# Two-layer graph attention on one core: input held in SBUF, matmul transposes at both ends, a reordered second layer and one more subtraction on GpSimd

## The chip, the cores and the metric

The kernel runs on one core of a Trainium2 chip. The time is the device time of one execution in microseconds (us); a profiled execution also has a span, from its first to its last instruction. The core's engines are TensorE (PE; its weight loads are PEld), VectorE (DVE), ScalarE (ACT), GpSimd (POOL) and SyncE (SP), which here issues every DMA.

## The reference

For each of 32 graphs of 256 nodes with 256 channels, two attention layers follow one another, each with a residual sum and a normalisation:

```python
x = layernorm(x + gnn0(x, adj, gamma, beta, w_qkv, w_out, b_out))   # 8 heads of 64
x = layernorm(x + gnn1(x, adj, Wq, Wk, Wv, Wo, bo))                 # 4 heads of 64
```

`gnn0` first normalises its input, with `gamma` and `beta`, and lets each node also see itself; `gnn1` does neither. In both, scores = q k^T / 8 for each head, set to a very large negative number where `adj` is false, then softmax, the product with v and an output projection with bias. Everything is float32 at input and output.

## The kernel before, in words

**Precision.** Each float32 matrix product is made of three float16 matmuls on a high half and a low half: ScalarE writes the high half (a copy to float16), and the low half is the difference between the value and the high half, made by VectorE or GpSimd. Weights are split so once, in "pieces" (`split_weights`, L896 and L1026), after being loaded into a part of `mid` (graphs 20 to 31) that is not used for graphs until later.

**Order.** Every engine runs the same list of iterations, one for each graph (`over_graphs`, L238): iterations -3 to 3 are written out, then a loop of two graphs a turn, then eight more written out around the change of layer, again a loop, and the last ones written out. The order of the work within an iteration is written by hand for each engine in its own function `iteration` (SP L561, POOL L739, ACT L906, DVE L1096, PE L1277). Engines meet only at semaphores, and each queue runs in order. An iteration `it` handles graph g = `Graph(it, 0)` and pieces of its neighbours, and a pair is two heads:

- TensorE: `scores` of the pairs of g, `transpose_even` (turns the even head's probabilities by matmuls against the identity), `values` of pairs of the graph before, and `works`: the projections of the next graph (QK chunks, one for each pair; V) and the output product (OUT) of graph g-2, from the lists `LAYER0` and `LAYER1` (L67 to L71). Two PSUM banks `work_ps` are shared in turns, so a chunk starts only when the one two before it has been read (`work_read`). In the second layer the order is: both pairs' scores, transposes of pair 1 of g-1, QK 0, values of pair 0 of g-1, QK 1, transposes of pair 0 of g, V, values of pair 1 of g-1, OUT.
- ScalarE: the exponentials (L861), all high halves (`high_part` L771, `odd_high` L838, `even_high` L829, `split_attention` L810, `split_input` L796) and the two normalisations (`apply_norm`, L791).
- VectorE: `mask_pair` (L1057) masks the scores and finds their extremes; `low_part` (L975), `odd_low` (L1049) and `even_low` (L1041) make low halves; `residual` (L990) adds the output product to `x_res`; then the statistics, `invert_sums` and `normalise_pair` (L1082).
- GpSimd: the masks from `adj` (L697), low halves of the attention output (L673), of the input (L664) and of those odd heads that `POOL_ODD` lists (L689; pairs 1 and 3 in the first layer, pair 0 in the second), the small chain of the normalisations (`normaliser`, L634) and `add_bias` (L724), which writes `x_res`.
- SyncE's queue: loads of `x` for the input (`x_in`, L461) and again for the residual (`x_res`, L478), of `adj` (L469); DMA transposes of the odd heads (`transpose_odd`, L514), of the attention output (L500) and of the split input (`hT`, L486); and `store` (L540), which copies the result of the first layer from `y_out` to `mid`, and that of the second to `out`.

**Start and end.** Graph 0 goes the same way as all others: statistics on VectorE, the small chain on GpSimd, normalisation on ScalarE, `affine` on GpSimd (L651), split, DMA transpose, then the first QK chunk. The last graph does so too: split, DMA transpose, output product, statistics, normalisation on ScalarE, store.

## Time and profile before

| what | value |
|---|---|
| time, median of 3 runs (lowest to highest) | 956.04 us (954.75 to 958.4) |
| the profiled execution: its own time, its span | 956.81 us, 953.8 us |
| TensorE busy | 896.6 us (94%), 11776 matmuls |
| VectorE busy | 868.5 us (91%) |
| ScalarE busy | 841.6 us (88%) |
| GpSimd busy | 735.5 us (77%) |
| DMA moved | 142.8 MB, mean 150 GB/s |
| granted TensorE clock, mean | 0.99 |

The page gives for each engine the time in which it had an instruction running. Matmuls overlap, so TensorE's busy time is no measure of how close it is to its limit; for it, starts of consecutive groups are compared. The chain that ended last covers only the last 3 us here, so the tables by stretch and the timelines are the views of most use.

### The profile page before, as it was taken

The page shows a single profiled execution, that of the slowest core. Times are in us where ns is not written, and L with a number is a line of the kernel's source. Part 1 is how long each engine was busy: PE and PEld are TensorE (multiplying, and loading weights), DVE is VectorE, ACT ScalarE, POOL GpSimd, SP SyncE. Part 2 cuts the span into 40 slices and gives each one's busy share as a digit, 9 for nine tenths or more (in the row PEclk, how much of TensorE's full clock was granted, in tenths as well). Part 3 has the DMA queues.
Part 4 walks back from the last instruction along what each step waited for, and adds up shares of the span by engine and source line. Part 5 has one row for each costly group of instructions (what it writes and reads, how often), then busy time and mean ns, then how long its engine had stood idle before and what let it go on. Part 6 is the DMA issues. An engine that isn't in the chain of part 4 may idle for free. (4 is left out here: it accounts for less than half of the span.)

```text
span 953.8 us, 36881 instructions
## 1 busy us (share of the span) xinstructions
PE 896.6 (94%) x11776; PEld 714.9 (75%) x11776; DVE 868.5 (91%) x2954; ACT 841.6 (88%) x1803; POOL 735.5 (77%) x875
## 2 busy tenths in 40 slices
PE   3899999999999999999999999999999999999984
PEld 2577767777777777777777777788788888888773
DVE  3999989999999999999999998989999999999993
ACT  4799989999998999999899998989899999999883
POOL 6567777777887777787777776687888888888864
PEclk9999999999999999999999999999999999999997
DMA  7469777777777777777777788788776767676873
GB/s 208 86 139 162 158 151 157 157 157 168 159 155 161 156 160 155 167 164 152 165 159 153 158 155 151 137 161 137 128 151 134 151 135 150 139 147 141 150 124 91
DMA packets 458805, 142.82 MB, mean 150 GB/s; under 512 B 425216, under 2 KB 454400, under 8 KB 458752
## 3 DMA queue, kind: packets, MB, share of 16 engines
q1 hardware_dynamic: 458752, 142.14, 73.2%
q8 instruction: 29, 0.48, 0.2%
q14 instruction: 24, 0.20, 0.1%
HBM read 24.64 MB, written 8.39 MB: 35 GB/s over the span
## 5 line engine op out<-in xcount | busy, mean ns | idle before, releaser
L861 ACT ACTIVATE prob<-score_ps,low_max 128x256 f32<-128x256 f32 x768 | 312.7, 477 | 40.8 <-DVE low_max L1068 39.4
L1068 DVE CUSTOM_DVE_ANT_0 score_ps<-score_ps,mask 128x256 f32<-128x256 f32 x768 | 302.3, 456 | 12.1 <-issue 7.8
L1148 PE MATMUL work_ps<-hT,w_hi 128*128 128x256 f16 x1536 | 263.6, 275 | 16.2 <-DMA hT<-h_split 15.6
L1148 PE MATMUL work_ps<-hT,w_lo 128*128 128x256 f16 x768 | 211.0, 275 | 0.0
L678 POOL TENSOR_TENSOR attn_split<-attn,attn_split 128x512 f16<-128x512 f32 x96 | 115.5, 1203 | 73.3 <-ACT attn_split L818 72.0
L1148 PEld LDWEIGHTS work_ps<-hT,w_hi 128*128 128x128 f16 x1536 | 144.8, 99 | 32.5 <-issue 15.8
L694 POOL TENSOR_TENSOR prob_split<-prob,prob_split 128x512 f16<-128x512 f32 x96 | 111.7, 1164 | 53.1 <-ACT prob_split L845 53.0
L1148 PE MATMUL work_ps<-wo_hi,attnT 128*128 128x256 f16 x768 | 138.6, 275 | 7.4 <-DMA attnT<-attn_split 7.4
L980 DVE SCALAR_TENSOR_TENSOR qk_lo<-work_ps,qk_hi 128x512 f16<-128x512 f32 x192 | 130.4, 679 | 5.2 <-ACT qk_hi L783 5.1
L1148 PE MATMUL work_ps<-w_hi,hT 128*128 128x512 f16 (+1 forms) x512 | 133.8, 326 | 0.0
L845 ACT ACTIVATE prob_split<-prob 128x512 f16<-128x512 f32 x192 | 122.3, 637 | 5.0
L705 POOL TENSOR_SCALAR mask<-adj_in 128x512 f32<-128x512 uint8 x64 | 123.3, 1927 | 0.0
L783 ACT ACTIVATE qk_hi<-work_ps 128x512 f16<-128x512 f32 x192 | 113.6, 592 | 10.4 <-PE work_ps L1148 8.9
L1237 PE MATMUL probT_ps<-ident,prob 128*128 128x128 f32 x640 | 104.7, 286 | 16.8 <-DVE probT_lo L1046 10.9
L1046 DVE TENSOR_TENSOR probT_lo<-probT_ps,probT_hi 128x512 f16<-128x512 f32 x160 | 109.2, 683 | 0.0
L1068 DVE DVE_READ_ACCUMULATOR2_ANT low_max<- 128x1 f32 x768 | 108.2, 141 | 0.0
L1222 PE MATMUL score_ps<-qk_hi 64*128 64x256 f16 x768 | 106.5, 274 | 1.5 <-ACT prob L861 1.5
L1237 PEld LDWEIGHTS probT_ps<-ident,prob 128*128 128x128 f32 x640 | 67.4, 141 | 53.0 <-issue 34.3
L836 ACT ACTIVATE probT_hi<-probT_ps 128x512 f16<-128x512 f32 x160 | 95.1, 594 | 12.4 <-PE probT_ps L1237 12.3
L1148 PE MATMUL work_ps<-wo_lo,attnT 128*128 128x256 f16 x384 | 105.6, 275 | 0.0
L1222 PE MATMUL score_ps<-qk_lo,qk_hi 64*128 64x256 f16 x768 | 104.9, 270 | 0.0
L1222 PE MATMUL score_ps<-qk_hi,qk_lo 64*128 64x256 f16 x768 | 104.8, 269 | 0.0
(74 smaller groups left out, 2534.6 us busy)
## 6 DMA issues: line engine op xcount, KB each, us to landing
x_in<-in_x SPq DMA_DIRECT2D x32, 256.0 KB, 2.9
x_res<-in_x SPq DMA_DIRECT2D x32, 256.0 KB, 3.0
mid<-y_out SPq DMA_DIRECT2D x32, 256.0 KB, 2.6
out<-y_out SPq DMA_DIRECT2D x32, 256.0 KB, 2.4
adj_in<-in_adj SPq DMA_DIRECT2D x64, 64.0 KB, 2.3
oddT<-prob_split SPq DMA_TRANSPOSE x192, 3.1
attnT<-attn_split SPq DMA_TRANSPOSE x96, 3.2
mid<-in_wqkv SPq DMA_DIRECT2D x4, 256.0 KB, 6.2
```

The source lines that it names most:

```text
L678: nc.gpsimd.tensor_tensor(attn_split[b][:, :, 1, :], attn[b][:, :, :], attn_split[b][:, :, 0, :], ALU.subtract).then_inc(attn_lo_done, 1)
L694: nc.gpsimd.tensor_tensor(prob_split[p % 2][:, 1], prob[p % 2][1][:, :, :], prob_split[p % 2][:, 0], ALU.subtract).then_inc(odd_lo_done[p ...
L705: nc.gpsimd.tensor_scalar(mask[g.par][:, :, :], adj_in[g.par][:, :, :], BIG, BIG, ALU.mult, ALU.subtract).then_inc(mask_raw if g.layer is ...
L783: e = nc.scalar.activation(qk_hi[:, qk_place(g, c.index), :], ps[:, :], ACT.Copy, scale=1 / WSCALE)
L845: nc.scalar.activation(prob_split[p % 2][:, 0], prob[p % 2][1][:, :, :], ACT.Copy).then_inc(odd_hi_done, 1)
L861: e = nc.scalar.activation(prob[p % 2][b][:, qt, :], score_ps[p % 2][b][:, qt * NODES:(qt + 1) * NODES], ACT.Exp, bias=low_max[:, p % 2, b ...
L980: e = nc.vector.scalar_tensor_tensor(out=qk_lo[:, qk_place(g, c.index), :], in0=ps[:, :], scalar=1 / WSCALE, in1=qk_hi[:, qk_place(g, c.in ...
L1046: nc.vector.tensor_tensor(probT_lo[p % 2][:, :, :], in_two(probT_ps), probT_hi[p % 2][:, :, :], ALU.subtract).then_inc(probT_lo_done, 1)
L1068: e = nc.vector.tensor_tensor_reduce(sc, sc, mask[g.par][:, qt, :], -SCALE, BIG, ALU.add, ALU.min, low_max[:, p % 2, b, qt:qt + 1])
L1148: m = nc.tensor.matmul(dst, a, b, start=n == 0, stop=n == len(mms) - 1)
L1222: m = nc.tensor.matmul(score_ps[p % 2][b][:, qt * NODES:(qt + 1) * NODES], q[rows, at, qt * P:(qt + 1) * P], k[rows, at, NODES:], start=n ...
L1237: m = nc.tensor.transpose(probT_ps[:, at:at + P], prob[p % 2][0][:, qt, kt * P:(kt + 1) * P], ident[:, :])
```

## The change

It has several parts, in one diff:

1. `x` is loaded straight into `mid`, where the residual and the statistics read it. The second load of `x` and the copy of the first layer's result into `mid` go; ScalarE writes that result into `mid` itself.
2. Graph 0 is normalised by VectorE alone (`first_input`), turned by four TensorE transposes (`turn_first`) and read from PSUM into `hT`, after 30 further TensorE transposes of the identity (`warm_up`) and with 8 more behind.
3. The last graph's attention output is turned by TensorE transposes too (`turn_last`), split from PSUM (`last_low`), and normalised by VectorE (`last_output`).
4. The weight pieces are split at other places (`split_after`).
5. In the second layer all engines get a new order, and pair 1 of each graph is divided by its sums in the same iteration as its values.
6. `POOL_ODD` gives GpSimd the odd head of pair 1 of the second layer as well.

```diff
+WARM_UP, WARM_AGAIN = 30, 8
-POOL_ODD = ((1, 3), (0,))
+POOL_ODD = ((1, 3), (0, 1))
...
+        split_after = {(-2, 2): pieces[:2], (-2, 3): pieces[2:V_PIECE], (-1, 1): pieces[V_PIECE:OUT_PIECE],
+                       (-1, 3): pieces[OUT_PIECE:OUT_PIECE + 2],
+                       **{(j, 3): pieces[OUT_PIECE + 2 + j:OUT_PIECE + 3 + j] for j in range(3)}}
...
             def load_input(g):
-                sp.dma_start(x_in[g.par][:, :, :], nodes_of(x, g)).then_inc(x_loaded[g.par], DMA)
+                sp.dma_start(mid_of(g), nodes_of(x, g)).then_inc(x_loaded[g.par], DMA)
-            def load_residual(g):
...
             def store(g):
+                if g is None or not g.live or g.layer is LAYER0:
+                    return
@@ sync: iteration @@
                 else:
                     p = 0
+                    if Graph(it, -1).layer is LAYER1:
+                        transpose_odd(*pairs_back(it, p + 1, 2))
+                    if last.layer is LAYER0:
+                        transpose_attention(last, 0)
                     load_adjacency(Graph(it, 2))
-                    load_residual(Graph(it, -1))
                     if Graph(it, -2).layer is LAYER1:
                         transpose_attention(Graph(it, -2), 0)
+                    transpose_odd(Graph(it, 0), p)
                     transpose_input(Graph(it, 2))
-                    transpose_odd(Graph(it, 0), p)
...
                     store(finished_graph(it))
-                    transpose_odd(Graph(it, 0), p + 1)
...
             load_input(Graph(iteration_of(0), 0))
+            load_input(Graph(iteration_of(0), 1))
@@ gpsimd: iteration @@
                 else:
+                    masks(it)
                     if Graph(it, -2).layer is LAYER1:
                         split_attention(Graph(it, -2), 0)
-                    masks(it)
+                    if last.layer is LAYER0:
+                        split_attention(last, 0)
                     split_input(after_next)
                     odd_low(Graph(it, 0), 0)
                     finish_statistics(finished_graph(it))
...
                     add_bias(last)
+                    odd_low(Graph(it, 0), 1)
@@ scalar: iteration @@
                 else:
                     p = 0
                     split_attentions(it, 0)
+                    high_parts(it, 2 * p - 1)
                     even_high(*pairs_back(it, p + 1, 2))
-                    high_parts(it, 2 * p - 1)
                     exponentials(Graph(it, 0), p, 0)
+                    split_input(Graph(it, 2))
+                    exponentials(Graph(it, 0), p, 1)
                     high_parts(it, 2 * p)
-                    exponentials(Graph(it, 0), p, 1)
                     odd_high(Graph(it, 0), p)
-                    split_input(Graph(it, 2))
                     high_parts(it, 2 * p + 1)
                     even_high(Graph(it, 0), p)
                     exponentials(Graph(it, 0), p + 1, 0)
                     exponentials(Graph(it, 0), p + 1, 1)
+                    high_parts(it, 2 * p + 2)
                     split_attentions(it, 1)
-                    high_parts(it, 2 * p + 2)
                     odd_high(Graph(it, 0), p + 1)
                     finish_output(finished_graph(it), (0, 1))
...
+            def first_input():
+                g, second = Graph(iteration_of(0), 0), Graph(iteration_of(0), 1)
+                partial_input_statistics(g)
+                mean_and_variance(x_norm, 1)
+                partial_input_statistics(second)
+                dve.wait_ge(x_norm.nmr_done, 1)
+                for t in range(NT):
+                    e = normalise_rows(normed, mid_of(g), x_norm, t)
...
+                nc.vector.tensor_tensor(scaled[:, :, :], normed[:, :, :], wide(gamma_b), ALU.mult).then_inc(x_scaled, 1)
+                dve.wait_ge(x_scaled, 1)
+                nc.vector.tensor_tensor(h_in[:, :, :], scaled[:, :, :], wide(beta_b), ALU.add).then_inc(h_ready, 1)
+                mean_and_variance(x_norm, 2)
+                dve.wait_ge(h_hi_done, 1)
+                nc.vector.tensor_tensor(hT[0][:, 1], in_two(probT_ps), hT[0][:, 0], ALU.subtract).then_inc(h_lo_done, 1)
+            def last_low(g):
+                for p in range(LAYER1.pairs):
+                    dve.wait_ge(last_hi_done, p + 1)
+                    nc.vector.tensor_tensor(last_attnT(g, 1, p), last_block(p), last_attnT(g, 0, p),
+                                            ALU.subtract).then_inc(last_lo_done, 1)
+            def last_output():
+                g = Graph(iteration_of(ALL - 1), 0)
...
+                for t in range(NT):
+                    e = normalise_rows(y_out[g.par], y[g.par], norm, t)
+                e.then_inc(last_finished, 1)
@@ vector: iteration @@
                 else:
                     p = 0
                     if Graph(it, -1).layer is LAYER1:
-                        normalise_pair(*pairs_back(it, p + 1, 4))
                         low_parts(it, 2 * p - 2)
                         odd_low(*pairs_back(it, p + 1, 2))
                     mask_pair(Graph(it, 0), p)
                     low_parts(it, 2 * p - 1)
+                    even_low(*pairs_back(it, p + 1, 2))
                     invert_sums(*pairs_back(it, p, 2))
-                    low_parts(it, 2 * p)
-                    even_low(*pairs_back(it, p + 1, 2))
                     output_statistics(it, 2 * p - 1)
                     normalise_pair(*pairs_back(it, p, 2))
+                    low_parts(it, 2 * p)
+                    odd_low(Graph(it, 0), p)
                     mask_pair(Graph(it, 0), p + 1)
                     low_parts(it, 2 * p + 1)
-                    odd_low(Graph(it, 0), p)
+                    even_low(Graph(it, 0), p)
                     invert_sums(*pairs_back(it, p + 1, 2))
-                    even_low(Graph(it, 0), p)
+                    normalise_pair(*pairs_back(it, p + 1, 2))
@@ tensor: iteration @@
                     p = 0
                     scores(Graph(it, 0), p)
+                    transpose_even(*pairs_back(it, p + 1, 2))
+                    values(*pairs_back(it, p, 2))
+                    works(it, 2 * p)
+                    works(it, 2 * p + 1)
                     scores(Graph(it, 0), p + 1)
-                    transpose_even(*pairs_back(it, p + 1, 2))
-                    works(it, 2 * p)
-                    values(*pairs_back(it, p, 2))
-                    works(it, 2 * p + 1)
                     transpose_even(Graph(it, 0), p)
+                    values(*pairs_back(it, p + 1, 2))
                     works(it, 2 * p + 2)
-                    values(*pairs_back(it, p + 1, 2))
                     works(it, 2 * p + 3)
...
             pe.wait_ge(constants, 6)
+            warm_up(WARM_UP)
+            turn_first()
+            warm_up(WARM_AGAIN)
```

## Rows read from the trace of the kernel before

**Rows 1.** Windows of one graph: first layer, second layer. Stretch, its length, busy us (instructions).

```profile
332.80:351.10 18.30, 18.30 (x243) 14.25 (x241) 17.45 (x62) 17.24 (x38) 14.59 (x19) 1.00 0.75 161
...
779.80:789.40 9.60, 9.41 (x130) 8.01 (x129) 9.18 (x32) 8.83 (x20) 8.34 (x10) 1.00 0.69 144
```

**Rows 2.** Timeline of TensorE in one graph of the second layer: start, us, what.

```profile
787.65 0.28 PE L1222 MATMUL score_ps<-qk_hi 64*128 64x256 f16 x2
...
789.06 0.66 PE L1237 MATMUL probT_ps<-ident,prob 128*128 128x128 f32 x4
...
789.56 0.38 PE L1148 MATMUL work_ps<-hT,w_hi 128*128 128x256 f16 x2
...
790.87 0.19 PE L1266 MATMUL value_ps<-v_hi,probT_hi 128*128 128x65 f16 x1
...
791.59 0.38 PE L1148 MATMUL work_ps<-hT,w_hi 128*128 128x256 f16 x2
...
793.25 0.66 PE L1237 MATMUL probT_ps<-ident,prob 128*128 128x128 f32 x4 [0.19 <-DVE probT_lo L1046]
```

**Rows 3.** Timeline of VectorE: two output sums, two graphs apart.

```profile
780.52 0.69 DVE L997 SCALAR_TENSOR_TENSOR y<-work_ps,x_res 128x512 f32<-128x512 f32 x1
...
799.74 0.69 DVE L997 SCALAR_TENSOR_TENSOR y<-work_ps,x_res 128x512 f32<-128x512 f32 x1
```

**Rows 4.** Groups by form, 700 to 890 us: VectorE's low half of an odd head.

```profile
L1054 DVE TENSOR_TENSOR prob_split<-prob,prob_split 128x512 f16<-128x512 f32 x20 | 13.6, 681 | 0.0
```

**Rows 5.** Timeline of VectorE after the change of layers: the same instruction.

```profile
640.59 1.60 DVE L1054 TENSOR_TENSOR prob_split<-prob,prob_split 128x512 f16<-128x512 f32 x1
```

**Rows 6.** Timeline of GpSimd, one graph of the second layer.

```profile
790.99 1.93 POOL L705 TENSOR_SCALAR mask<-adj_in 128x512 f32<-128x512 uint8 x1
...
793.93 1.16 POOL L669 TENSOR_TENSOR h_split<-mid,h_split 128x512 f16<-128x512 f16 x1 [1.01 <-ACT h_split L807]
...
795.05 1.16 POOL L694 TENSOR_TENSOR prob_split<-prob,prob_split 128x512 f16<-128x512 f32 x1
...
796.16 0.20 POOL L637 TENSOR_TENSOR y_stats_vpe<-y_stats_mv,eps_t 128x2 f32<-128x2 f32 x1
...
797.72 1.74 POOL L736 TENSOR_TENSOR x_res<-mid,bias 128x512 f32<-128x512 f32 x1
```

**Rows 7.** Groups by form, 200 to 550 us: GpSimd's bias addition in the first layer.

```profile
L736 POOL TENSOR_TENSOR x_res<-x_res,bias 128x512 f32<-128x512 f32 x19 | 24.2, 1272 | 0.0
```

**Rows 8.** Timelines of ScalarE and of the SyncE queue, second layer.

```profile
785.71 1.23 SPq L496 DMA_TRANSPOSE hT<-h_split  x1
...
796.02 0.63 ACT L787 ACTIVATE v_hi<-work_ps 128x512 f16<-128x512 f32 x1
```

**Rows 9.** DMA issues: KB each, median us from issue to landing.

```profile
mid<-in_wqkv SPq DMA_DIRECT2D x4, 256.0 KB, 6.2
...
hT<-h_split SPq DMA_TRANSPOSE x64, 3.2
```

**Rows 10.** Timeline of the start, all engines.

```profile
10.87 3.12 ACT L899 ACTIVATE w_hi<-mid 128x512 f16<-128x512 f32 x5
...
15.60 0.59 PE L1148 MATMUL work_ps<-hT,w_hi 128*128 128x256 f16 x2 [15.60 <-DMA hT<-h_split]
...
19.18 0.34 PE L1148 MATMUL work_ps<-hT,w_lo 128*128 128x256 f16 x1
...
25.85 0.43 DVE L1068 CUSTOM_DVE_ANT_0 score_ps<-score_ps,mask 128x256 f32<-128x256 f32 x1
```

**Rows 11.** Timeline of the end, all engines.

```profile
938.87 0.61 ACT L818 ACTIVATE attn_split<-attn 128x512 f16<-128x512 f32 x1
...
944.05 0.27 PE L1148 MATMUL work_ps<-wo_hi,attnT 128*128 128x256 f16 x1 [4.41 <-DMA attnT<-attn_split]
...
946.58 0.69 DVE L997 SCALAR_TENSOR_TENSOR y<-work_ps,x_res 128x512 f32<-128x512 f32 x1 [5.04 <-PE work_ps L1148]
...
950.07 1.09 ACT L793 ACTIVATE y_out<-y,y_stats_nmr,y_stats_rstd 128x256 f32<-128x256 f32 x2 [5.79 <-POOL y_stats_nmr L645]
```

More of the change, by code:

```diff
@@ L124, in moved, with which @@
         return p in MOVED[self.layer.index]
+    def which(self, p):
+        return MOVED[self.layer.index].index(p)
     def turned(self, p):
@@ L448, in wait_for_mid @@
             if g.it.fixed:
[L449 to L452 removed]
+                eng.wait_ge(finished, GRAPHS if g.index > PEEL else g.index + 1)
         block = ctx.enter_context(nc.Block())
@@ L1177, in output_product @@
                 g = c.graph
-                for half in range(2 - g.layer.index):
+                last = g.is_number(ALL - 1)
+                for half in range(0 if last else 2 - g.layer.index):
                     pe.wait_ge(attnT_loaded[g.half_buffer(half)], DMA * (g.half_turn() + 1))
@@ L1184, in output_product @@
                         continue
+                    if last and t == 0:
+                        pe.wait_ge(last_lo_done, LAYER1.pairs)
                     m = split_product(work_ps[c.bank][:, t * EMB:(t + 1) * EMB],
@@ L1271, in values, with turn_last @@
                 m.then_inc(values_done, 1)
+                if g.is_number(ALL - 1):
+                    turn_last(g, p)
+            def turn_last(g, p):
+                pe.wait_ge(attn_done, g.pair(p) + 1)
+                pe.wait_ge(probs, g.head(p + 1))
+                for t in range(NT):
+                    m = nc.tensor.transpose(last_block(p)[:, t, :], attn[g.half_buffer(0)][:, t, p * P:(p + 1) * P],
+                                            ident[:, :])
+                m.then_inc(last_turned, 1)
             def works(it, slot):
```

180 lines of the change are left out of this document (107 added, 73 removed).

## The prediction

> **What bounds the kernel now.** I read the busy time by stretch first, one graph of each layer [rows 1]. In the first layer a graph takes 18.3 us and TensorE is busy for all of it, while VectorE has 17.45 us of work and GpSimd 14.59. In the second layer a graph takes 9.6 us: VectorE 9.18, TensorE 9.41, ScalarE 8.83, GpSimd 8.34. Since TensorE's busy time overlaps, I then compared the starts of its groups [rows 2]: the scores of two pairs take 1.41 us, four transposes 0.50, a QK chunk 1.31, the values of a pair 0.72, and one wait is shown, 0.19 us for VectorE's low half of the transposed head. The period, from two output sums [rows 3], is (799.74 - 780.52) / 2 = 9.61 us; without that wait TensorE's own work would be 9.61 - 0.19 = 9.42 us, perhaps 9.35 as the drain ahead of the wait goes too. So the first layer hangs on TensorE, the second on VectorE with TensorE 2% behind. Last come the ends: the first QK matmul starts at 15.60, the first mask at 25.85 [rows 10], and near the end TensorE waits 4.41 us for one DMA transpose before the last output sum at 946.58 [rows 11].
>
> **First layer.** Going: one load of x and one copy into `mid` for each graph, both issued by SyncE. ScalarE writes the same number of elements to another place, GpSimd adds the bias as before. TensorE hides it all and keeps every instruction: 0, bounded by 0.1 us a graph either way (3 us over 30), because the transposes of the odd heads queue behind fewer issues, and ScalarE writes where a DMA wrote. I take 0.
>
> **Second layer, VectorE.** The low half of pair 1 leaves it: 0.68 us a graph [rows 4], so its 9.18 becomes 8.5. It isn't the bound afterwards.
>
> **Second layer, GpSimd.** It gains 1.16 us. Its new queue by start to start [rows 6]: mask 1.93, attention low 1.12 (as the input's, 793.93 to 795.05), input low 1.12, two odd lows of 1.11, the small chain 1.56 (796.16 to 797.72), bias 1.27. The bias takes 1.74 there and 1.27 in the first layer [rows 7]; the long form overlaps VectorE's odd low, which is gone. Sum 9.22 us. Full, but under 9.61.
>
> The Trainium skill (Perfetto Trace Analysis, Optimizing Scalar/DVE Operations) warns that moving work between VectorE and GpSimd might not help, since they share a read port. By that the 1.74 would stay and the sum be 9.7; the rows bear out the collision but only beside the instruction that leaves.
>
> **Second layer, the new loop of waits.** This decides. ScalarE makes the high half of pair 1 late, behind V's high half. GpSimd then does odd low 1.11, the next mask 1.93, attention low 1.12, input low 1.12, odd low of pair 0 1.16, in this order: 6.4. SyncE now transposes pair 0's odd head ahead of the input (before, behind it), and an issue takes 1.23, with its waits some 1.5 [rows 8]; then the input's transpose lands 3.2 us after its issue [rows 9]. With 0.3 for three hand-overs, 11.5 us from the odd high half to the QK chunk that reads the input. From there to V's end TensorE has QK 0 and QK 1 (2.62), the second pair's scores (0.7), transposes (0.5), values (0.8) and V (1.31), 6.1 with the drain; ScalarE's two high halves are 0.63 long and start half a microsecond apart [rows 8], 1.2. Sum 18.8 to 19.0, and it spans two graphs: 9.4 to 9.5 us each. TensorE's floor is 9.35 to 9.42, and splitting the scores adds a group change. I take 9.50: 0.11 us less than now, for some 30 of the 32 graphs (the first ones are in the change of layer), **3.3 us**. The other hand-overs have room by the same rows: the attention's transpose about 0.7 us, pair 1's odd head about 1, the output sum ahead of QK 1 none or a little.
>
> **Change of layer.** VectorE's odd low takes 1.60 us instead of 0.68 there [rows 5], twice, each while GpSimd adds a bias. Both go: **1.8 us**. The copy into `mid` isn't waited for, now or then.
>
> **Start.** The DMA transpose and GpSimd's two products of graph 0 go; VectorE does them, estimated 0.7 each from rows 4. h would then be ready near 10 us, but the weights aren't: their loads land a median 6.2 us after issue [rows 9], ScalarE splits them from 10.87 on [rows 10], and graph 1's x (256 KB) now goes ahead of them, about 0.5 to 1 us. First piece high 0.6 and low 0.7: first matmul near 12.8 instead of 15.60, 2.8 earlier. V's and the output's pieces, before split while the engines idled, now stand between the chunks (about 1.1 high and 1.2 low each), so the first mask comes only some 1.4 us earlier than 25.85; then three of the four pieces that VectorE split within graph 0 are elsewhere, 3 x 0.6 = 1.8. Together **3.2 us**, bounds 1.4 and 6.
>
> The first 17 matmuls start at 15.60 to 19.18, 0.21 us apart [rows 10], against 12 in 1.31 us, 0.11 apart, later [rows 2]: the first is TensorE at 1.2 GHz, the second at 2.4, after nothing but idling before. It costs 17 x 0.10 = 1.7 us. The 38 new transposes of the identity are to run in that idle time and cost nothing there, if they raise the clock. No row shows transposes alone doing it.
>
> The Trainium skill (TensorE: Matmul & The Clock Gate, Part 4: PE-mode transpose) says they don't: the full clock doesn't engage for transpose mode. That is the rival "cold start" below.
>
> **End.** ScalarE's high half of the last attention starts at 938.87, behind the normalisation of graph 61, and the output sum at 946.58 [rows 11]. New: two high halves of 256 columns, 0.54 each by half of the 1.09 at 950.07, one low half 0.4, then 12 matmuls, 1.3 at full clock, 2.5 at half clock as from 944.05. With 0.3 of hand-overs the sum starts at 941.9 to 943.1; I take 942.4, **4.2 us**. VectorE's normalisation instead of ScalarE's 1.09 saves **0.5 us**. The two turns on TensorE wait for VectorE and ScalarE ahead of the last values, with nothing else queued that is urgent but OUT of graph 62: 0.
>
> **Sum.** 3.3 + 1.8 + 3.2 + 4.2 + 0.5 = 13.0 us off the profiled execution's 956.81 (span 953.8), giving 943.8; that execution is 0.77 above the median of the runs, so 943.0.
>
> **The rivals.**
> - Cold start, chance 0.12: transposes don't raise the clock, 1.7 us more at the start: 944.7. For it: every row at full clock follows ordinary matmuls. Against: nothing.
> - TensorE's floor is reached, chance 0.24: the input's transposes are in time, 9.35 us a graph. A gain of 0.26 x 30 = 7.8 in place of 3.3: 938.5. For it: my loop holds estimated hand-overs of a few tenths.
> - GpSimd lags a little, chance 0.16: the queue is 9.22 full, and each delay reaches SyncE's in-order queue. At 9.75 us a graph, 0.14 x 30 = 4.2 lost instead of 3.3 gained: 950.5.
> - Slower, chance 0.04: GpSimd's wait for the input's high half, 1.01 us now [rows 6], isn't swallowed by the later odd low, so that its period is 9.22 + 1.01 = 10.23. Then 0.62 x 30 = 18.6 lost and 9.7 gained at the ends: 956.0 + 8.9 = 964.9. It decides from 9.61 + 9.7 / 30 = 9.93 us a graph. Against it: ScalarE makes that half one exponential earlier than before, while GpSimd comes 1.1 later.
> - The short ends don't shorten, because the layers' first and last graphs wait for something else (weights, graph 62), chance 0.06: only 2 of the 7.9 us: 949.
>
> **How the numbers follow.** The forecast has 0.38, and the likeliest value is its 943.0. About 0.5% (4.8 us) is what a measurement can tell from no change here: faster means below 951.3, slower above 960.8. All cases but the slower one, and part of the lag case, lie below 951.3: faster 0.87, same 0.09, slower 0.04. The range reaches from the floor case with the larger bounds at the start (938.5 - 3 - 3 = 932) to the lag case with a worse start (950.5 + 1.8 = 952.5).
>
> **What would show it.** Output sums of the second layer 9.5 us apart; no odd low on VectorE there and no GpSimd bias over 1.3 us; a wait of TensorE's QK 0 for the DMA into `hT` (if instead only group changes remain, the floor was reached; if GpSimd shows no waits, the lag case); first QK matmul near 12.8 and the first ones 0.11 apart; first mask near 24.4; last output sum 7 us ahead of the end and 4 earlier against graph 62's. The first layer's period must stay as it is. A second layer above 9.75 or a first layer off by over 0.2 would make the prediction wrong.

## The result and the profile after

The changed kernel takes 950.17 us (median; 948.49 to 951.05) against 955.54 for the kernel before on the same chip: ratio 0.9942, interval 0.9927 to 0.9957. That is 5.4 us less. The forecast was 13.0 less. The profiled execution is the fastest of its six (948.49, span 946.8), while that of before lay above its median, so the two traces differ by 7.0; a second profiled run of the changed kernel has a span of 948.0.

First the windows of one graph in each layer, with the columns of [rows 1]:

```profile
332.45:350.79 18.34, 18.34 (x243) 14.30 (x241) 17.49 (x63) 17.27 (x38) 14.62 (x19) 1.00 0.66 132
776.96:786.41 9.45, 9.45 (x129) 7.69 (x128) 8.55 (x31) 8.81 (x20) 9.02 (x11) 1.00 0.70 148
```

The first layer is as before. In the second VectorE fell from 9.18 us to 8.55, GpSimd rose from 8.34 to 9.02, and TensorE has no gap. Next GpSimd's timeline there, which answers [rows 6]:

```profile
775.64 1.93 POOL L717 TENSOR_SCALAR mask<-adj_in 128x512 f32<-128x512 uint8 x1
777.53 1.16 POOL L690 TENSOR_TENSOR attn_split<-attn,attn_split 128x512 f16<-128x512 f32 x1
778.65 1.17 POOL L681 TENSOR_TENSOR h_split<-mid,h_split 128x512 f16<-128x512 f16 x1
779.77 1.17 POOL L706 TENSOR_TENSOR prob_split<-prob,prob_split 128x512 f16<-128x512 f32 x1
...
782.46 1.27 POOL L746 TENSOR_TENSOR x_res<-mid,bias 128x512 f32<-128x512 f32 x1
783.90 1.16 POOL L706 TENSOR_TENSOR prob_split<-prob,prob_split 128x512 f16<-128x512 f32 x1 [0.17 <-ACT prob_split L868]
```

The queue is as forecast: nearly full, the bias at 1.27, the wait for the input's high half gone. The input's transpose is issued at 782.78, lands 3.1 us later, and its QK chunk starts at 786.04. In every second graph values to QK takes 0.90 us instead of 0.72. That is the alternation of 9.45 and 9.55 us.

A table over the whole span reads best by VectorE's output sums (`y<-work_ps`), which every graph has once. The numbers are worked out from their starts in each trace (us; columns: start to the sum of graph 7; 7 to 26, first layer; 26 to 36, change of layer; 36 to 57, the loop of the second layer; one graph of it; 57 to 60; 60 to 63; the rest):

```
                        to 7    7-26   26-36   36-57  a graph  57-60  60-63  rest
before                202.64  351.80  139.62  201.78   9.61   30.34  20.40   7.2
changed               202.71  351.41  137.33  199.44   9.50   29.83  19.00   7.1
changed, again        204.55  351.34  137.07  199.58   9.50   30.28  18.10   7.1
part 1                200.73  351.37  138.87  211.27  10.06   29.04  20.55   7.3
parts 1, 4            205.19  351.30  138.67  211.14  10.05   29.08  20.51   7.2
parts 1, 4, 5         203.44  351.45  138.86  197.89   9.42   28.69  20.21   7.3
all but part 6        204.34  351.32  137.62  198.22   9.44   29.96  19.52   7.0
part 6 alone          203.95  351.75  139.44  207.16   9.86   30.00  21.08   7.2
last version          199.55  351.90  139.24  197.81   9.42   28.79  16.03   7.1
```

The short columns scatter by 1 to 3 us between runs of nearly the same code: over the nine traces that have parts 1, 4, 5 and 6, the change of layer takes 136.5 to 139.8 us and the stretch from 57 to 60 takes 28.6 to 31.5. In the iterations that are written out, a DMA transpose of an odd head sometimes lands 3.6 to 5.7 us after its issue instead of 3.1, and TensorE may wait (1.17 us at 127.10 in the trace of before). The loop's column repeats to 0.01 a graph. So single traces decide about the loop, and medians with several traces about the ends.

The start of the changed kernel, the lines that answer to [rows 10]:

```profile
1.89 6.20 PE L1404 MATMUL value_ps<-ident 128*128 128x128 f32 x30 [1.89 <-POOL v_hi L643]
...
10.87 0.60 ACT L813 ACTIVATE hT<-probT_ps 128x512 f16<-128x512 f32 x1 [8.78 <-PE probT_ps L1411]
...
13.58 0.61 PE L1228 MATMUL work_ps<-hT,w_hi 128*128 128x256 f16 x2 [1.21 <-DVE w_lo L1105]
...
16.32 1.45 DVE L1105 SCALAR_TENSOR_TENSOR w_lo<-mid,w_hi 128x1024 f16<-128x1024 f32 x1 [0.99 <-ACT w_hi L924]
...
16.77 2.12 POOL L673 TENSOR_TENSOR h_in<-scaled,beta_b 128x512 f32<-128x512 f32 x1
...
18.93 0.63 ACT L823 ACTIVATE h_split<-h_in 128x512 f16<-128x512 f32 x1 [1.97 <-POOL h_in L673]
19.46 1.08 ACT L794 ACTIVATE qk_hi<-work_ps 128x512 f16<-128x512 f32 x2
...
24.62 1.19 DVE L1105 SCALAR_TENSOR_TENSOR wo_lo<-mid,wo_hi 128x1024 f16<-128x1024 f32 x1
25.73 0.69 DVE L1105 SCALAR_TENSOR_TENSOR w_lo<-mid,w_hi 128x512 f16<-128x512 f32 x1
26.33 0.43 DVE L1144 CUSTOM_DVE_ANT_0 score_ps<-score_ps,mask 128x256 f32<-128x256 f32 x1
```

The first QK matmul is 2.0 us earlier (1.3 in the second trace, at 14.32), the first mask 0.5 later (1.2 in the second, at 27.07). Between them ScalarE stands 1.97 us at the split of graph 1's input, with the high half of the second chunk queued behind it, and VectorE splits two weight pieces right ahead of the mask. The 30 transposes take 6.20 us: they start 0.213 apart up to 7.49, and the last ones 0.11 apart. The pace has fallen back by 10.9, and the first QK matmuls come 0.21 apart.

The end, answering to [rows 11]:

```profile
929.73 0.69 PE L1367 MATMUL score_ps<-ident,attn 128*128 128x128 f32 x2 [1.92 <-DVE attn L1168]
931.90 0.21 PE L1353 MATMUL value_ps<-v_hi,probT_hi 128*128 128x65 f16 x1 [1.49 <-issue]
934.11 0.69 PE L1367 MATMUL score_ps<-ident,attn 128*128 128x128 f32 x2 [0.74 <-DVE attn L1168]
934.60 0.42 PE L1228 MATMUL work_ps<-wo_hi,attnT 128*128 128x256 f16 x1
...
937.40 0.69 DVE L1022 SCALAR_TENSOR_TENSOR y<-work_ps,x_res 128x512 f32<-128x512 f32 x1 [1.72 <-PE work_ps L1228]
939.72 0.69 DVE L1022 SCALAR_TENSOR_TENSOR y<-work_ps,x_res 128x512 f32<-128x512 f32 x1 [0.46 <-PE work_ps L1228]
```

The DMA wait of 4.41 us is gone. In its place are three short waits, and behind the last turn not one output product but two, 24 matmuls at half pace.

### The profile page after: what moved, and what is told of

Read it like the earlier page. It is cut to its first block and busy times, and to the rows that moved or that the text cites. A ratio compares the mean times of both kernels' runs of the same rounds, so it can differ in the third digit from the quotient of the medians.

```text
span 946.8 us, 37018 instructions
## 1 busy us (share of the span) xinstructions
PE 908.5 (96%) x11822; PEld 717.5 (76%) x11822; DVE 849.0 (90%) x2931; ACT 836.3 (88%) x1800; POOL 754.4 (80%) x903
## 5 line engine op out<-in xcount | busy, mean ns | idle before, releaser
L706 POOL TENSOR_TENSOR prob_split<-prob,prob_split 128x512 f16<-128x512 f32 x128 | 149.0, 1164 | 68.3 <-ACT prob_split L868 68.2
```

Of the source, the lines that this page charges most:

```text
L706: nc.gpsimd.tensor_tensor(prob_split[p % 2][:, 1], prob[p % 2][1][:, :, :], prob_split[p % 2][:, 0], ALU.subtract).then_inc(odd_lo_done[p ...
```

## Experiments

Ratios are to the kernel before on the same chip. I go from the second layer to the start and the end.

### Taking the change apart

**The changed kernel again:** 

> The changed kernel once more, for its interval and as the measure for the others of this call. Expected 950.2 us, 0.9942 of the kernel before, within 0.15%.

949.94 us, 0.9939 (0.9919 to 0.9959), as expected.

**Part 6 undone.**

```diff
-POOL_ODD = ((1, 3), (0, 1))
+POOL_ODD = ((1, 3), (0,))
```

> Part 6 undone: VectorE makes the low half of pair 1 in the second layer again, in the new order. Theory: it takes 0.68 us beside nothing or 1.6 beside GpSimd's bias, in an engine that has about 1 us of waits a graph, so the period goes from 9.5 to 9.6 to 9.7 and the change of layer loses 1.8: 954 to 957. Rival: with the new order TensorE is the bound in either case, and the time stays at 950.2 within 1.

947.80 us, 0.9925 (0.9907 to 0.9943). Theory and rival both miss: the loop is faster without part 6, 9.44 us a graph instead of 9.50. VectorE makes the low half in 0.70 us at a place in the new order where GpSimd's bias doesn't run, and the input's transpose costs less: values to QK takes 0.76 to 0.80 us in every second graph instead of 0.90. By the ratios part 6 costs some 1.3 us (the intervals overlap; the loop, which repeats, gives 21 x 0.065 = 1.4 too).

**Part 6 alone, in the old order.**

```diff
-POOL_ODD = ((1, 3), (0,))
+POOL_ODD = ((1, 3), (0, 1))
...
                     add_bias(last)
+                    odd_low(Graph(it, 0), 1)
```

> The kernel before with part 6 alone: GpSimd makes the low half of pair 1 of the second layer at the end of its iteration, all other orders as they were. Theory: in the old order VectorE is the bound with 9.18 us of work, so taking 0.68 from it gives the period 9.5 and the change of layer its 1.8: 955.5 - 3.3 - 1.8 = 950.4, and the reordering by itself is worth little. Rival: the old order waits for what GpSimd now makes late (its masks and its low half of the input), the period stays at 9.6 or grows to 9.8: 955 to 962, and the gain of the change needs the new order.

961.31 us, 1.0054 (1.0037 to 1.0071): the rival. Graphs take 9.86 us on average, and late in the loop 9.57 and 10.19 in turn. GpSimd is late with the attention's low half, and the output product waits for its transpose:

```profile
862.01 1.15 POOL L694 TENSOR_TENSOR prob_split<-prob,prob_split 128x512 f16<-128x512 f32 x1
863.13 1.15 POOL L678 TENSOR_TENSOR attn_split<-attn,attn_split 128x512 f16<-128x512 f32 x1
...
869.05 0.28 PE L1149 MATMUL work_ps<-wo_hi,attnT 128*128 128x256 f16 x1 [0.46 <-DMA attnT<-attn_split]
```

**Parts 1 and 4 alone** (ends, orders and `POOL_ODD` as before).

```diff
-                sp.dma_start(x_in[g.par][:, :, :], nodes_of(x, g)).then_inc(x_loaded[g.par], DMA)
+                sp.dma_start(mid_of(g), nodes_of(x, g)).then_inc(x_loaded[g.par], DMA)
...
+        split_after = {(-2, 2): pieces[:2], (-2, 3): pieces[2:V_PIECE], (-1, 1): pieces[V_PIECE:OUT_PIECE],
```

> The kernel before with parts 1 and 4 alone (x loaded straight into mid, no copy, weight pieces at their new places); old start, old end, old orders of the second layer, pair 1's low half on VectorE. Theory: both are worth nothing, 955.5 within 1.5, second layer 9.61 a graph. Rival: part 1 frees SyncE's queue and the DMA engines enough to bring part of the gain, 953 or less.

963.67 us, 1.0084 (1.0066 to 1.0103), 8.8 us slower than before, by a change that I had put at nothing. The loop's groups by form, 700 to 890 us:

```profile
L1120 DVE TENSOR_TENSOR prob_split<-prob,prob_split 128x512 f16<-128x512 f32 x19 | 28.0, 1475 | 0.0
...
L742 POOL TENSOR_TENSOR x_res<-mid,bias 128x512 f32<-128x512 f32 x19 | 24.2, 1273 | 0.5
```

Against [rows 4, 6], where VectorE's low half took 0.68 and GpSimd's bias 1.74, the two have changed roles. In the kernel before, VectorE starts 0.08 us ahead of the bias at 797.72 [rows 6]:

```profile
797.64 0.68 DVE L1054 TENSOR_TENSOR prob_split<-prob,prob_split 128x512 f16<-128x512 f32 x1
```

With parts 1 and 4 alone the bias is first, by 0.3 to 0.4:

```profile
792.37 1.27 POOL L742 TENSOR_TENSOR x_res<-mid,bias 128x512 f32<-128x512 f32 x1
...
802.47 1.27 POOL L742 TENSOR_TENSOR x_res<-mid,bias 128x512 f32<-128x512 f32 x1
```

```profile
792.74 1.45 DVE L1120 TENSOR_TENSOR prob_split<-prob,prob_split 128x512 f16<-128x512 f32 x1
...
802.77 1.52 DVE L1120 TENSOR_TENSOR prob_split<-prob,prob_split 128x512 f16<-128x512 f32 x1
```

If the second to start must wait for the first, the loss falls on VectorE, the bound of this loop, in one form, and on GpSimd, which has slack, in the other. Three runs test this.

**The kernel before, with VectorE late.**

```diff
+                        for k in range(2):
+                            nc.vector.tensor_tensor(idle_d[k][:, :], eps_t[:, :], eps_t[:, :], ALU.add)
                         odd_low(*pairs_back(it, p + 1, 2))
```

> The kernel before with two tiny additions on VectorE (2 elements a partition, into scratch) ahead of pair 1's low half in the second layer. In the kernel before that low half starts 0.08 us ahead of GpSimd's bias addition and takes 0.68, while the bias takes 1.73; with parts 1 and 4 alone the bias starts 0.4 ahead, takes 1.27, and the low half takes 1.48. Theory: whichever of the two starts first runs at its own speed and the other one waits for it; so some 0.2 us of delay turns the kernel before into the slow form: bias 1.27, low half 1.3 to 1.5, second layer 10.0 to 10.1 a graph, time 963 to 966. Rival: the order of starts decides nothing, the low half stays at 0.68 and only the delay itself counts: 9.7 to 9.8 a graph, 958 to 960.

967.56 us, 1.0129 (1.0109 to 1.0148), 10.13 us a graph. The time is 1.6 us above the theory's range and 7.6 above the rival's. In one point the lines differ from the theory: the low half keeps its 0.68, because it is the tiny addition ahead of it that is caught.

```profile
793.24 0.68 DVE L986 SCALAR_TENSOR_TENSOR v_lo<-work_ps,v_hi 128x512 f16<-128x512 f32 x1
793.47 1.27 POOL L737 TENSOR_TENSOR x_res<-mid,bias 128x512 f32<-128x512 f32 x1
...
793.84 0.98 DVE L1127 TENSOR_TENSOR idle_d<-eps_t 128x2 f32<-128x2 f32 x2
794.75 0.68 DVE L1055 TENSOR_TENSOR prob_split<-prob,prob_split 128x512 f16<-128x512 f32 x1
```

Two additions of 2 elements take 0.98 us: the first one ends with the bias, at 794.74. V's low half, which reads PSUM (`work_ps`), runs beside the bias at its usual 0.68.

**Parts 1 and 4, with GpSimd late.**

```diff
+                    for k in range(4):
+                        nc.gpsimd.tensor_tensor(idle_p[k][:, :], eps_t[:, :], minus_half[:, :], ALU.add)
                     add_bias(last)
```

> Parts 1 and 4 alone (963.7 us) with four tiny additions on GpSimd ahead of its bias addition in the second layer, so that VectorE's low half of pair 1 comes first again. Theory: low half back to 0.68, bias 1.7, second layer 9.6 to 9.7 a graph, time 955 to 957. Rival: parts 1 and 4 slow the second layer in another way (the place of tiles in memory, a longer wait of the input's split); then 963 or more.

955.30 us, 0.9996 (0.9985 to 1.0008): the theory's time, and 8.4 us come back by four useless instructions. The low half runs from 796.57 in 0.68, and the bias starts after it, at 797.56, in 1.27: no collision at all, 9.66 us a graph. Shown, then: the order of these two starts is worth 0.4 us a graph.

**Part 1 alone.** Against parts 1 and 4 alone:

```diff
-        split_after = {(-2, 2): pieces[:2], (-2, 3): pieces[2:V_PIECE], (-1, 1): pieces[V_PIECE:OUT_PIECE],
+        split_after = {(-2, 2): pieces[:V_PIECE], (-2, 3): pieces[V_PIECE:OUT_PIECE + 1],
```

> The kernel before with part 1 alone, the weight pieces at their old places. Theory: part 1 changes no instruction of the second layer's loop, so if the order of starts there has two steady forms, it is what happened at the change of layer that picks one; part 1 alone then gives either the form of 9.61 (955.5) or that of 10.06 (964), and nothing between. Rival: part 4 costs by itself at the start, about 2 us, and part 1 the rest, 962.

961.55 us, 1.0059 (1.0043 to 1.0076), the slow form (low half 1.49). So part 1 flips the loop, though the loop keeps all its computing instructions and transfers. What there shifts the starts (other places in memory, other waits, other times at entry) stays open. At the start part 1 seems to give something: 200.73 at the sum of graph 7, against 201.9 to 204.0 in three runs without it. What part 1 is worth in the new order no run shows.

**Parts 1, 4 and 5.** To parts 1 and 4 comes the whole of the second layer's orders, on VectorE for example:

```diff
                     low_parts(it, 2 * p)
+                    odd_low(Graph(it, 0), p)
                     mask_pair(Graph(it, 0), p + 1)
```

> The same with part 5 as well: the new orders of the second layer, but the old ends and pair 1's low half on VectorE. Theory, from the run in which part 6 alone was undone: the new order does all that the second layer gains, since it gives VectorE nothing to wait for in time; 9.44 a graph in the loop against 9.61, 0.17 x 22 = 3.7, and some 2 at the change of layer: 5 to 6 less than parts 1 and 4 alone, 950. Rival: the gain of that run came from GpSimd's shorter list alone, and the order without the short end is worth under 2: 954.

950.16 us, 0.9958 (0.9942 to 0.9975), the theory's time: 13.5 us below parts 1 and 4 by the medians, 12.0 by the ratios. The new order puts VectorE's low half (0.70) elsewhere than the bias, and the loop is at TensorE's own 9.42. It is part 5 that makes the second layer faster; part 6 takes a little of it back.

**SyncE's order.**

```diff
-                    transpose_odd(Graph(it, 0), p)
                     transpose_input(Graph(it, 2))
+                    transpose_odd(Graph(it, 0), p)
```

> In the second layer SyncE issues the transpose of the input ahead of that of pair 0's odd head, as before the change. Theory: the input's transpose, now landing just as its QK chunk starts, comes 1 to 2 us sooner, and the 0.18 us that the chunk waits in every second graph goes: 16 x 0.17 = 2.7 less at most, 948. Rival: the odd head then lands 1.3 later and the values of pair 0 wait for it, 0.2 to 0.5 a graph: 956 to 965.

951.50 us, 0.9958 (0.9945 to 0.9970); 9.52 us a graph. Both mechanisms are there, and they cancel: values to QK now takes 0.73 us in every graph, but in every second one the values of pair 0 start 0.17 late, 0.12 behind the landing of the odd head (landing at 777.91, values at 778.03).

### The start

**Without the transposes of the identity** (`WARM_UP, WARM_AGAIN = 0, 0`). 

> The 38 transposes of the identity at the start are left out (they compute nothing that is used). Theory: they never raised the clock, since the 30 of them ran 0.207 us apart from first to last and the first QK matmuls behind them 0.21 apart; without them the time stays at 950.2 within 0.5 us, and the first QK matmul still starts near 13.6. Rival: they do bring the clock up a little sooner (the matmuls come 0.11 apart only from 18.5 on in either case, but perhaps later without them); then 1 to 2 us more, 951.5.

947.60 us, 0.9912 (0.9888 to 0.9935). The time is 2.3 us below that of the changed kernel again, where the theory had it equal, though the intervals overlap. The first mask comes at 27.02, against 27.07, so the difference doesn't come from there.

The theory's premise was a misreading. The 0.207 us each is a mean over two paces. In the changed kernel again, the same thirty transposes take 5.00 us, 14 of them in 2.60 us first and 14 in 1.30 later:

```profile
1.89 5.00 PE L1404 MATMUL value_ps<-ident 128*128 128x128 f32 x30 [1.89 <-POOL v_hi L643]
```

```profile
2.20:4.80 2.60, 2.60 (x14) 2.60 (x13) 1.00 (x4) 0.00 (x0) 0.00 (x0) 1.00 0.70 235
5.20:6.50 1.30, 1.30 (x14) 1.30 (x13) 0.47 (x2) 0.00 (x0) 1.10 (x3) 1.00 0.50 88
```

In all seven traces with these transposes the pace doubles within the thirty, 3.0 to 5.6 us after the first. The Trainium skill (TensorE: Matmul & The Clock Gate, Part 4: PE-mode transpose) says that the full clock doesn't engage for transposes; these traces disagree with it, and the measurement decides. But the pace doesn't last: TensorE then idles 2.1 to 4.3 us until `h_in` is there, and in five of the seven traces the pace falls back at 10.9 to 12.1. In four of them the first QK matmuls come 0.21 apart; in the fifth (the later split) it is up again by then, and in two (SyncE's order and the fillers) it hadn't fallen, so that in these three they come 0.11 apart. The time from the first QK matmul to the first mask is 12.75 us both in the changed kernel and here, so the mask doesn't wait for the warm-up.

**Float16 matmuls instead.**

```diff
-                    nc.tensor.transpose(value_ps[:, 0:P], ident[:, :], ident[:, :])
+                    nc.tensor.matmul(value_ps[:, 0:NODES], warm[:, 0:P], warm[:, :], start=True, stop=True)
```

> The transposes of the identity are replaced by ordinary float16 matmuls on zeros, 60 ahead of the four real transposes and 22 behind them. Theory: float16 matmuls raise the granted clock, so the first 24 QK matmuls come 0.11 apart instead of 0.21, 2.4 us less TensorE time; of that 1 to 2 us reach the end, since the first scores also wait for ScalarE's and VectorE's splits: 948.7. Rival one: the clock rises but the splits set the first scores, gain 0 to 0.3. Rival two: these matmuls don't raise the clock either (0.21 apart still), gain 0.

951.64 us, 0.9947 (0.9930 to 0.9965), with 60 matmuls ahead of the turn and 22 behind it. Rival one: the first QK pair takes 0.39 us instead of 0.61, yet the first mask stays at 27.11, again 12.75 us after the first QK matmul. TensorE isn't what the start waits for.

**Part 2 undone.**

```diff
-            warm_up(WARM_UP)
-            turn_first()
-            warm_up(WARM_AGAIN)
...
-            first_input()
```

> Part 2 undone: graph 0 goes through GpSimd's products and the DMA transpose again, no transposes of the identity, and graph 1's x is loaded where it was; the weight pieces stay where the change put them. Theory: the short start brings nothing, because the weight splits and the half clock fill what it frees (first mask at 26.33 against 25.85 before): within 1 us of the changed kernel, 950.2. Rival, as forecast: without it 3.2 us more, 953.4. A third way: since the pieces now lie between the chunks, the old start is later still than before, first mask near 28.5, and the time 952.5.

948.17 us, 0.9922 (0.9905 to 0.9939): not slower than the changed kernel, and 1.0 below the theory's range. First mask 27.69, sum of graph 7 at 203.31.

**Graph 1's input split later.**

```diff
-                        if p == 2:
+                        if p == 2 and not (it.fixed and it.j == -1):
                             split_input(Graph(it, 2))
...
                         high_parts(it, 2 * p + 1)
+                        if p == 2 and it.fixed and it.j == -1:
+                            split_input(Graph(it, 2))
...
+                    first = it.fixed and it.j == -1
+                    if first:
+                        masks(it)
                     split_input(after_next)
```

> The changed kernel, but in the iteration before graph 0 ScalarE splits the input of graph 1 after the high halves of QK chunks 0 to 2 instead of after the first one, and GpSimd makes the first mask ahead of the low half of that input. Theory: the first scores wait for this split, which stands in ScalarE's queue ahead of the second chunk's high half and waits 2 us for GpSimd's normalised input; so the first scores come about 1.5 to 2 us earlier (22 to 22.8 instead of 24.3) and the time is 1 to 2 less, 948.5. Rival: the next item in line (V's piece of the weights, the low half of the first chunk, the mask) takes its place at once, and the first mask comes within 0.5 of 27.1.

947.42 us, 0.9929 (0.9911 to 0.9947). The first mask comes 1.1 us earlier than in the changed kernel again. From the first QK matmul to the first mask it is 11.67 us (14.31 to 25.98), against 12.75 in the changed kernel and without the warm-up: 1.1 less, which repeats in the two later runs with this split. The time is the theory's, the scores come at 23.5 and not at 22 to 22.8, and part of the rival is true too: the weight pieces now stand ahead of the mask, with the scores ready at 24:

```profile
24.27 1.19 DVE L1111 SCALAR_TENSOR_TENSOR wo_lo<-mid,wo_hi 128x1024 f16<-128x1024 f32 x1
25.38 0.69 DVE L1111 SCALAR_TENSOR_TENSOR w_lo<-mid,w_hi 128x512 f16<-128x512 f32 x1
25.98 0.43 DVE L1150 CUSTOM_DVE_ANT_0 score_ps<-score_ps,mask 128x256 f32<-128x256 f32 x1
```

### The end

**Part 3 undone.**

```diff
-            last_output()
...
-                last = g.is_number(ALL - 1)
+                last = g.is_number(ALL)
```

> Part 3 undone: the last graph goes through the DMA transpose and ScalarE's normalisation again, all else as changed. Theory: the short end saves what was forecast of it (about 4 us) but the pair-by-pair order takes as much in the last iterations, where no next graph hides its hand-overs (the last two took 11.0 and 11.5 us instead of 9.5); so without the short end 954, 0.9985 of the kernel before. Rival: the short end itself is worth nothing (half clock, output of graph 62 queued behind the turn): 950.2.

953.14 us, 0.9968 (0.9952 to 0.9984): 2.8 us more than the changed kernel (0.9968 - 0.9939 = 0.0029). Between theory and rival. My theory's second half falls: the new order doesn't lengthen the last graphs. From sum 60 to 63 the eight runs with the old end took 20.2 to 21.9 us in either order, and the eight with the short end, without fillers, 17.3 to 19.5.

**Fillers.** `fill` issues float16 matmuls of 128x256 into a score bank that is no longer read, 27 in all.

```diff
+                if p == 0:
+                    pe.wait_ge(probs, g.head(0) + 4)
+                fill(14 if p == 0 else 5)
                 pe.wait_ge(attn_done, g.pair(p) + 1)
...
                 m.then_inc(last_turned, 1)
+                if p == 0:
+                    fill(8)
```

> The changed kernel with 27 float16 matmuls (14, 8 and 5) that compute nothing, put where TensorE idles between the last values and the last two output products. Theory: the clock falls because TensorE idles there, and with the fillers the 24 matmuls of the last two output products come 0.11 apart instead of 0.21: 2.2 us less at the end, 947.9. Rival: the fillers don't keep the clock up, or delay the turns that stand behind them: 0 to 1 us more.

948.96 us, 0.9925 (0.9904 to 0.9947). Windows near the end, the changed kernel again and then this one (length, busy us of PE, PEld, DVE, ACT, POOL, granted clock, DMA share, GB/s):

```profile
933.00:936.00 3.00, 1.90 (x26) 1.74 (x27) 0.94 (x3) 1.36 (x3) 1.27 (x2) 0.57 0.64 159
936.00:939.00 3.00, 3.00 (x16) 2.11 (x14) 0.59 (x2) 0.38 (x1) 0.00 (x0) 0.50 0.01 4
```

```profile
933.00:936.00 3.00, 1.72 (x14) 1.08 (x13) 0.69 (x5) 1.00 (x3) 2.49 (x6) 1.00 1.15 157
936.00:939.00 3.00, 2.80 (x41) 2.37 (x42) 1.36 (x4) 0.74 (x3) 0.19 (x1) 1.00 0.48 129
```

The granted clock is 0.50 (1.2 GHz) from 936 to 939 in both traces of the changed kernel, where most of its last 24 matmuls lie, 0.21 apart; with fillers it is 1.00 (2.4 GHz), and all 24 come 0.11 apart. From sum 60 to 63 it takes 16.45 us; in the four runs with fillers 15.8 to 16.5. That is the theory's mechanism, though the time is only 1.0 us below the changed kernel again where the theory had 2.2. In three of the eight traces with the short end and no fillers, 8 to 11 of the 24 came at full pace without help, so the gain differs from execution to execution.

### Put together

**Part 6 undone, late split, float16 warm-up, fillers**, each edit as above, with 14 matmuls instead of 22 behind the turn. 

> The changed kernel with four things together: VectorE makes pair 1's low half in the second layer again; graph 1's input is split behind the first chunks; float16 matmuls (60 and 14) in place of the transposes of the identity; fillers at the end. Theory, by the single runs: 1.5 + 1.2 + 1.6 off the changed kernel's 950.2 and a little more since the first QK matmuls now run at full clock and are waited for: 945 to 946.5. Rival: the gains don't add, since the float16 warm-up alone measured 1.7 above the changed kernel: 947.5 or more.

946.20 us, 0.9897 (0.9880 to 0.9913): the theory.

**The same without any warm-up.** 

> The four-part version (946.2) with nothing in place of the transposes of the identity at the start, instead of float16 matmuls. Theory: the first scores hang on the splits and on ScalarE's queue, not on TensorE, so the warm-up is worth nothing in either form: 946.2 within 1, first mask at 26 within 0.6. Rival: with the queue put right the half clock of the first 24 matmuls now shows: 947.5, first mask near 27.

944.38 us, 0.9884 (0.9861 to 0.9906), 0.8 below the theory's range, first mask 25.64: no warm-up is at least as good.

**Old start and old weight places, part 1, new order, short end with fillers.** 

> The kernel before's start with its weight pieces at the old places (parts 2 and 4 undone), part 1, the new order of the second layer, pair 1's low half on VectorE, the short end with fillers. Theory: six kernels with the old start reached the sixth graph at about 202.3 with the old places and 203.8 with the new, those with the new start at 204.0, and 202.3 with the late split; so this one is as fast as the version with the late split, 946.2 within 1.5. Rival: the short start is worth its forecast once the queue is put right, and this one is 2 or more behind it.

942.47 us, 0.9859 (0.9836 to 0.9881), 2.2 below the theory's range: the fastest of all, 14 us below the kernel before and, by the ratios, 8 below the changed one. It keeps parts 1, 3 and 5, adds 27 filler matmuls, and drops parts 2, 4 and 6.

```profile
15.71 0.59 PE L1221 MATMUL work_ps<-hT,w_hi 128*128 128x256 f16 x2 [15.71 <-DMA hT<-h_split]
```

```profile
26.02 0.43 DVE L1138 CUSTOM_DVE_ANT_0 score_ps<-score_ps,mask 128x256 f32<-128x256 f32 x1
```

Its first QK matmul comes 2.1 us after that of the changed kernel's first trace, its first mask 0.3 before.

## Why the prediction was wrong

It was wrong by size: 5.4 us less instead of 13.0. The step that failed first is the start. Its 3.2 us didn't arrive: the two traces of the changed kernel reach the sum of graph 7 at 0.1 and 1.9 us after that of before. The second is the end, forecast at 4.7 with the normalisation: the last three sums and the rest gave 1.6 and 2.5. The other stages gave 5.5 and 5.3 against a forecast of 5.1. By parts, stacked in one order, from the ratios x 955.5: part 1 +5.6; part 4 +2.4; part 5 -12.0; parts 2 and 3 -3.2; part 6 +1.3 to 1.6. Each has some 2 us of uncertainty, and in another order they would be worth other amounts: part 6 alone costs 5 in the old order. The sum, -5.6 to -5.9, must come out at the ratio of the changed kernel, since each part is a difference of neighbours.

- **First layer, 0:** the steady period was right. Missed were the iterations written out at its start, where part 1 alone came 1.2 to 3.2 us earlier at graph 7, in a single trace. Fewer late transposes would be a reason, but the traces don't bear it out: before graph 7, seven land 3.6 us or more after issue in the kernel before, five with part 1 alone, and one with parts 1 and 4, which is the latest there (205.19). The reason stays open.
- **Second layer, 3.3:** the period was right to the digit, 9.50, and over the loop's 21 graphs it gave 2.3. The credit was wrong. TensorE's own period is 9.42, as I read it, and the odd 0.08 is the input's transpose, my loop of waits. But I let part 6 pay for the gain, and weighed the collision only as a charge on GpSimd's bias, 1.74 against 1.27 [rows 6, 7]. It is a lock that goes to whichever starts first, and the kernel before stood 0.08 us from the form that costs 0.45 us a graph. The Trainium skill (SBUF — State Buffer, SBUF: two separate sides) states just this of VectorE with two SBUF inputs and GpSimd; the runs agree, with the 0.98 us for two additions of 2 elements, and with the PSUM reader that isn't held up. The Trainium skill's page that I cited, Perfetto Trace Analysis (Optimizing Scalar/DVE Operations), warns that such a move might not help: part 6 didn't, though by GpSimd's full queue and not by a collision.
- **Change of layer, 1.8:** 26 to 36 shows 2.3 and 2.6 less. But this fits by luck as much as by reason: over all nine traces with parts 1, 4, 5 and 6 it is 0.2 more to 3.2 less, 1.6 on average. VectorE's 1.60 us low halves [rows 5] weren't shown to be the cause: part 6 alone, which removes them, gives 0.2 there, and parts 1 and 4 give 1.0, both within the scatter.
- **Start, 3.2:** this failed, and all of it. The first QK matmul starts at 13.6 and 14.3, and not at 12.8, since ScalarE waits for the weights to land. Of the 2.8 saved there I kept 1.4 at the mask and added 1.8 for pieces moved away from VectorE. But from the first QK matmul to the first mask it is 10.25 us in the kernel before and 12.75 in the changed one, 2.5 more and not 1.4. I had not walked ScalarE's queue between the two, where graph 1's split stands and waits for GpSimd's `h_in`, itself 2.12 us long beside VectorE's weight split; splitting later gives 1.1 back. And I priced the moved pieces as free elsewhere, while `wo_lo` and `w_lo` came to stand directly ahead of the first mask. At graph 7 the old start with old places and part 1 is at 199.6 and 200.7, with new places at 203.2 to 205.2, the short start with new places at 202.7 to 204.8. So part 4 costs about 3.6 by the means (203.8 against 200.1, from four traces and two), 2.4 by the ratios, and part 2 gives nothing that shows above the scatter.
- **Warm-up:** the rival "cold start" (0.12) had the wrong mechanism: the transposes do raise the pace, in all seven traces, but behind the idle time that follows it is down again at the first QK matmul in four. Its 1.7 us didn't show in either case, since the first mask doesn't wait for TensorE.
- **End, 4.2 + 0.5:** it gave 2.8. The clock was mis-sized: I took a middle value for 12 matmuls, and there were 24, since graph 62's product comes only behind the turn, nearly all at half clock. With fillers 60 to 63 is 4.4 us shorter than before (20.40 to 16.0), the forecast size. The normalisation's 0.5 was mis-sized too: from the last sum to the end it is 7.2 to 7.3 us in all traces with the old end and 7.0 to 7.1 with the new one, 0.2 less.

The lag rival's number, 950.5, was met by another way: its 9.75 never appeared.

## What to carry to other kernels

When a term saves time at one point of the start or end, follow the queue of every engine from there to the next point that all wait for, before it is booked. Look for pairs of SBUF-to-SBUF instructions on VectorE and GpSimd that start within a few tenths of a microsecond of each other: any change, even one far away, can turn the loser into the winner, and the loss counts only on the engine that bounds. Judge the parts of a large change by undoing each: here part 2 gave nothing and part 6 and, by the start's columns, part 4 cost time, and leaving the three out and filling the waits at the end was worth another 8 us. And don't read a pace from a mean: 30 instructions at 0.207 us each were two groups, at 0.213 and at 0.11.

## What the runs showed of the hardware

- A 2-element addition on VectorE that reads SBUF waited 0.9 us for a GpSimd addition under way, while a 512-element one that reads PSUM ran at 0.68 beside it.
- Thirty float32 transposes of the identity in a row went from 0.213 to 0.11 us apart in each of seven traces, 3.0 to 5.6 us after the first, and so did float16 matmuls in the same place (from 0.21 to 0.11, after 5.3 to 5.7 us). Float16 matmuls up to and behind the turn kept this pace to the first QK pair (0.39 us instead of 0.61); with the transposes and an idle time of 2.1 to 4.3 us behind them, the first QK pair was at this pace in three traces of seven.
- At the start the granted clock of a stretch doesn't follow the pace: without the warm-up it reads 1.00 from 14 to 16 us, where the first QK pair takes the same 0.61 us as at 0.50 in the changed kernel. Near the start the distance of matmuls is the better clock.
- Traces of one and the same kernel differ by 1 to 2 us in the iterations that are written out, and by 0.01 us a graph in the loops. DMA transposes of the odd heads, 3.1 us from issue to landing in the loops, took up to 5.7 outside them.
